# State-space stage: silus of two units grouped, clamped exponents in two banks, output product in halves

### What is the reference?

```python
xn = _layernorm(x)
proj = hidden_states @ in_proj_w              # gate, hbc, dt
y = depthwise_conv(hbc, conv_w, K=4); hbc = silu(y + conv_b)
...
dt = softplus(dt + dt_bias); cum = cumsum(dt * A)
diff = cum[:, :, :, None, :] - cum[:, :, None, :, :]
decay = exp(where(i >= j, diff, -inf))
scores = einsum('bcihn,bcjhn->bcijh', C_c, B_c) * decay * dt_c
Y_diag = einsum('bcijh,bcjhp->bcihp', scores, x_c)
...                                            # states, recurrence over chunks, Y_off
yh = Y_diag + Y_off + D_param * x
hidden = yh * silu(gate)
hidden = hidden * rsqrt(mean(hidden**2) + EPS) * norm_w
s = hidden @ out_proj_w
```

### Which lines change?

- ScalarE does the silus of two units (two gates, two convolutions) together, in every second slot.
- The mask matmul (`pick`, `later`) goes. The differences of both heads come from matmuls over 10 rows each, at rows 0 and 32, into two banks of `pd`; ScalarE clamps both with one Relu and takes both exponents with one Exp, and VectorE makes both scores with one multiplication.
- The output projection of two units is done in two halves, in successive slots, in one bank; VectorE adds each half.
- The first weights of the stage are loaded and split in the stage before.
- The lists of stages have a new order on each engine; the rows of cumulated decay come in four transfers a unit instead of two.

```diff
+            sp.wait_ge(w_lo_done, DYN + KT)
+            sp.dma_start(first_raw[:, :], w_xg[0:2].rearrange("e p n -> p e n")).then_inc(first_in, 16)
...
+            def first_high():
+                act.wait_ge(first_in, 16)
+                act.wait_ge(w_lo_done, DYN + KT)
+                act.activation(first_hi_w[:, :], first_raw[:, :], ACT.Copy).then_inc(first_hi, 1)
...
+            def first_low():
+                dve.wait_ge(first_hi, 1)
+                dve.tensor_tensor(first_lo_w[:, :], first_raw[:, :], first_hi_w[:, :].bitcast(F32), ALU.subtract)\
+                   .then_inc(first_lo, 1)
...
-        w_raw = sb("w_raw", [P, 2, KT, 2 * P])
-        w_hi = sb("w_hi", [P, 2, KT, 2 * P], F32R)
-        w_lo = sb("w_lo", [P, 2, KT, 2 * P], F32R)
+        w_raw, w_hi, w_lo = (w[:, :].rearrange("p (e k n) -> p e k n", e=2, k=KT) for w in first_w)
...
-        own = sb("own", [P, 2, 2, P], F32R)
-        other = sb("other", [P, 2, 2, SEQ], F32R)
+        own = sb("own", [P, 2, P], F32R)
+        other = sb("other", [P, 2, CPB, P], F32R)
         flags = sb("flags", [P, CPB, P])
-        later = sb("later", [P, CPB, P], F32R)
-        pick = sb("pick", [P, P], F32R)
...
-        h_hi, h_lo = sb("h_hi", [P, 2, SEQ], F32R), sb("h_lo", [P, 2, SEQ], F32R)
+        h_hi, h_lo = sb("h_hi", [P, R, SEQ], F32R), sb("h_lo", [P, R, SEQ], F32R)
         sq = sb("sq", [P, 2, SEQ])
-        px, pg, pt, pyd, ps, pd = (pb(n) for n in ("px", "pg", "pt", "pyd", "ps", "pd"))
-        po = pb("po", CPB * DM)
+        px, pg, pt, pyd, ps, po = (pb(n) for n in ("px", "pg", "pt", "pyd", "ps", "po"))
+        pd = pb("pd", (2, SEQ))
...
             def cum_rows(k, j):
                 r, b, pair = j % 2, j // 2, 2 * k + j % 2
-                if isinstance(k, int) and k == 0 and j < 2:
-                    sp.wait_ge(rows_set, 9)
-                wait(sp, d_ready, 2 * (N(k, j) - 2))
-                heads = rows_d[bass.ds(2 * pair, 2), b, :, :]
-                sp.dma_start(other[0:2, r, :, :].bitcast(F32), heads.rearrange("e s t -> s e t")).then_inc(other_in[r], 16)
-                sp.dma_start(own[2:2 + 2 * CPB, r, :, :].bitcast(F32), heads.rearrange("e s (c t) -> (s c) e t", t=P)).then_inc(own_in[r], 16)
+                if first(k) and j < 2:
+                    sp.wait_ge(flags_done, FLAGS)
+                wait(sp, d_ready, N(k, j) - 2)
+                for e in range(2):
+                    head = rows_d[bass.ds(2 * pair + e, 1), b, :, :]
+                    sp.dma_start(other[RG * e:RG * e + 2, r, :, :].rearrange("s c t -> s (c t)").bitcast(F32),
+                                 head.rearrange("e s t -> (e s) t")).then_inc(other_in[r], 16)
+                    sp.dma_start(own[RG * e + 2:RG * e + 2 + 2 * CPB, r, :].bitcast(F32),
+                                 head.rearrange("e s (c t) -> (e s c) t", t=P)).then_inc(own_in[r], 16)
...
-            def decay_difference(k, j, e):
+            def differences(k, j):
                 n, r = N(k, j), j % 2
-                pe.wait_ge(own_in[r], 16 * (4 * k + j // 2 + 1))
-                pe.wait_ge(other_in[r], 16 * (4 * k + j // 2 + 1))
-                wait(pe, m_ready, 2 * (n - 1) + e)
-                if e == 0:
-                    pe.matmul(pd[:, :], pick[:, :], later[:, :, :].rearrange("p c t -> p (c t)"), start=True, stop=False)
-                pe.matmul(pd[:, :], own[:, r, e, :], other[:, r, e, :], start=(e == 1), stop=True).then_inc(d_ready, 1)
-
-            def difference_first(k, j):
-                decay_difference(k, j, 0)
-
-            def difference_second(k, j):
-                decay_difference(k, j, 1)
+                if first(k) and j == 0:
+                    pe.wait_ge(own_set, 2)
+                pe.wait_ge(own_in[r], 32 * (4 * k + j // 2 + 1))
+                pe.wait_ge(other_in[r], 32 * (4 * k + j // 2 + 1))
+                wait(pe, m_ready, n - 1)
+                for e in range(2):
+                    rows = slice(RG * e, RG * e + 2 + 2 * CPB)
+                    last = pe.matmul(pd[:, e, :], own[rows, r, :], other[rows, r, :, :].rearrange("s c t -> s (c t)"),
+                                     start=True, stop=True)
+                last.then_inc(d_ready, 1)
...
-            def project_out(k, j):
-                n, e = N(k, j), j % 2
-                if j == 0:
+            def project_half(k, j, half):
+                if j == 1 and half == 0:
                     pe.wait_ge(wo_ready, k + 1)
-                pe.wait_ge(h_lo_done, n)
-                if e == 0:
-                    wait(pe, oacc_done, BATCH * k + j // 2)
-
-
-                for c in range(CPB):
-                    cs = slice(c * P, (c + 1) * P)
-                    last = split_matmuls(pe, po[:, c * DM:(c + 1) * DM], [h_hi[:, j % 2, cs]], [h_lo[:, j % 2, cs]],
-                                         [wo_hi[:, e, :]], [wo_lo[:, e, :]], seeded=(e == 1 or c % 2 == 1), more=(e == 0))
+                if half == 0:
+                    pe.wait_ge(h_lo_done, N(k, j))
+                wait(pe, oacc_done, halves_of(k, j, half) - 1)
+                for i in range(2):
+                    cs = slice((2 * half + i) * P, (2 * half + i + 1) * P)
+                    for e in range(2):
+                        u = (j - 1 + e) % R
+                        last = split_matmuls(pe, po[:, i * DM:(i + 1) * DM], [h_hi[:, u, cs]], [h_lo[:, u, cs]],
+                                             [wo_hi[:, e, :]], [wo_lo[:, e, :]], seeded=(i + e > 0), more=(e == 0))
                 last.then_inc(out_done, 1)
...
-            pipeline(pe, (project_x, 0), (difference_first, 2), (y_off, 4), (project_gate, 0), (states, 3), (transposes, 2),
-                     (difference_second, 2), (project_out, 6), (y_diag, 3))
+            def project_first(k, j):
+                project_half(k, j, 0)
+
+            def project_second(k, j):
+                project_half(k, j, 1)
+
+            pipeline(pe, (project_x, 0), (project_gate, 0), (differences, 2), (y_off, 4), (odd(project_second), 7),
+                     (odd(project_first), 6), (states, 3), (transposes, 2), (y_diag, 3))
...
-            def decay(k, j, e):
-                act.wait_ge(d_ready, 2 * N(k, j) - 1 + e)
-                if e == 1:
-                    act.activation(pd[:, :], pd[:, :], ACT.Relu).then_inc(relu_done, 1)
-                    act.wait_ge(relu_done, N(k, j))
-                act.activation(pd[:, :], pd[:, :], ACT.Exp, scale=(1.0, -1.0)[e]).then_inc(exp_done, 1)
-
-            def decay_first(k, j):
-                decay(k, j, 0)
-
-            def decay_second(k, j):
-                decay(k, j, 1)
+            def clamp(k, j):
+                act.wait_ge(d_ready, N(k, j))
+                act.activation(pd[:, :, :], pd[:, :, :], ACT.Relu).then_inc(relu_done, 1)
+
+            def decay(k, j):
+                act.wait_ge(relu_done, N(k, j))
+                act.activation(pd[:, :, :], pd[:, :, :], ACT.Exp, scale=-1.0).then_inc(exp_done, 1)
...
-            pipeline(act, (decay_first, 2), (split_high, -1), (out_weights_high, 0), (conv_first, 0), (squares, 6),
-                     (h_high, 5), (first_state, 3), (decay_second, 2), (gate, 0), (conv_silu, 1))
+            pipeline(act, (odd(gate), 1), (even(conv_silu), 2), (odd(conv_silu), 1), (h_high, 5), (even(gate), 0),
+                     (conv_first, 0), (clamp, 2), (split_high, -1), (decay, 2), (squares, 6), (out_weights_high, 0),
+                     (first_state, 3))
...
-            def scores(k, j, e):
+            def scores(k, j):
                 c = j // 2 * CPB
-                dve.wait_ge(exp_done, 2 * N(k, j) - 1 + e)
+                dve.wait_ge(exp_done, N(k, j))
                 wait(dve, yd_done, N(k, j) - R)
-                dve.scalar_tensor_tensor(m_t[:, j % R, e, :], pd[:, :], 1.0,
-                                         cb_m[:, c:c + CPB, :].rearrange("p c i -> p (c i)"), ALU.min, ALU.mult)\
-                   .then_inc(m_ready, 1)
-
-            def scores_first(k, j):
-                scores(k, j, 0)
-
-            def scores_second(k, j):
-                scores(k, j, 1)
+                dve.tensor_tensor(m_t[:, j % R, :, :], pd[:, :, :],
+                                  cb_m[:, c:c + CPB, :].rearrange("p c i -> p (c i)").unsqueeze(1).broadcast_to([P, 2, SEQ]),
+                                  ALU.mult).then_inc(m_ready, 1)
...
-            def add_out(k, j):
-                if j % 2 == 0:
-                    return
-                if isinstance(k, int) and k == 0 and j == 1:
-                    dve.wait_ge(zeroed, 2)
-                dve.wait_ge(out_done, N(k, j))
-                b = j // 2
-                acc = out_acc[:, b * CPB:(b + 1) * CPB, :].rearrange("p c d -> p (c d)")
+            def add_half(k, j, half):
+                if first(k) and j == 1 and half == 0:
+                    dve.wait_ge(zeroed, 1)
+                dve.wait_ge(out_done, halves_of(k, j, half))
+                c = j // 2 * CPB + 2 * half
```

(168 more changed lines are left out.)

### What does the profiler show before the change?

One profiled execution on the slowest core, in us unless ns is written; L12 is line 12 of the kernel. 1 busy time (PEld: TensorE's weight loads), 2 busy tenths in 40 slices (PEclk: granted clock), 3 DMA queues, 4 the chain that ended last, 5 costly groups with the idle time before them and its releaser, 6 DMA issues. The chain is left out here.

```text
span 1870.9 us, 40963 instructions
## 1 busy us (share of the span) xinstructions
PE 1650.9 (88%) x11559; PEld 1387.5 (74%) x11559; DVE 1375.9 (74%) x3089; ACT 1412.0 (75%) x2656; POOL 934.1 (50%) x933
## 2 busy tenths in 40 slices
PE   7989599999999999999999999943399999959990
PEld 6878488888888888888888888842266666638880
DVE  6474498899889888998898899855576856734445
ACT  5543399999999999999999999922176867746761
POOL 0000167777677777777776777740122314225663
PEclk9999799999999999999999999975699999989995
DMA  3471211111111111111111111141143333449736
GB/s 121 135 213 46 56 49 36 41 46 46 35 41 46 46 35 41 46 44 35 43 45 40 32 45 36 29 135 49 34 81 84 76 76 84 92 135 317 243 112 224
DMA packets 155555, 148.28 MB, mean 79 GB/s; under 512 B 53191, under 2 KB 137934, under 8 KB 155346
## 3 DMA queue, kind: packets, MB, share of 16 engines
q1 hardware_dynamic: 123058, 101.34, 20.5%
q10 hardware_dynamic: 24016, 26.67, 4.9%
q0 software_dynamic: 8400, 19.29, 2.9%
HBM read 90.79 MB, written 47.91 MB: 74 GB/s over the span
## 5 line engine op out<-in xcount | busy, mean ns | idle before, releaser
L1009 DVE SCALAR_TENSOR_TENSOR ssm_y<-ssm_px,ssm_prm,ssm_y 128x511 f32<-128x511 f32 (+2 forms) x384 | 286.5, 746 | 14.9 <-ACT ssm_y L930 5.9
L1117 POOL TENSOR_TENSOR ssm_h_lo<-ssm_t,ssm_h_hi 128x512 fp32r<-128x512 f32 x128 | 165.7, 1295 | 96.7 <-ACT ssm_h_hi L976 96.7
L1105 POOL TENSOR_TENSOR ssm_t<-ssm_t 128x384 f32<-128x384 f32 x128 | 129.7, 1013 | 130.7 <-DVE ssm_t L1063 130.7
L1027 DVE SCALAR_TENSOR_TENSOR ssm_m_t<-ssm_pd,cb_m 128x512 f32<-128x512 f32 x256 | 175.1, 684 | 12.5 <-ACT ssm_pd L950 11.3
L1587 ACT ACTIVATE at_pe_<-at_sc,at_nm 128x128 f32<-128x128 f32 (+3 forms) x256 | 136.3, 546 | 49.2 <-DVE at_nm L1669 45.7
L950 ACT ACT_TABLE_LOAD x128 | 164.2, 1283 | 2.3
L1123 POOL TENSOR_TENSOR sq_acc<-sq_acc,ssm_sq 128x512 f32<-128x512 f32 x128 | 165.8, 1295 | 0.1
L1111 POOL TENSOR_TENSOR ssm_t<-ssm_t,ssm_sg 128x512 f32<-128x512 f32 x128 | 164.2, 1283 | 0.1
L937 ACT ACT_TABLE_LOAD x126 | 161.7, 1283 | 2.2
L950 ACT ACTIVATE ssm_pd<-ssm_pd 128x512 f32<-128x512 f32 x256 | 149.0, 582 | 8.0 <-PE ssm_pd L852 2.5
L1663 DVE TENSOR_REDUCE at_mx<-at_sc 128x1 f32<-128x128 f32 (+3 forms) x256 | 124.6, 487 | 37.4 <-PE at_sc L1472 35.6
(11 more groups left out here) (345 smaller groups left out, 5129.8 us busy)
## 6 DMA issues: line engine op xcount, KB each, us to landing
ssm_er<-ecum SPq DMA_DIRECT2D x256, 96.0 KB, 2.7
sorted<-blank ACTq DMA_DIRECT2D x1, 12730.0 KB
moe_xr<-sorted SPq DMA_DIRECT2D x23, 536.0 KB
at_stack<-at_split SPq DMA_DIRECT2D x192, 64.0 KB
ssm_w_raw<-in_w_xg SPq DMA_DIRECT2D x16, 512.0 KB, 3.7
moe_pl<-planes SPq DMA_DIRECT2D x32, 256.0 KB, 5.8
ssm_wo_raw<-in_w_out SPq DMA_DIRECT2D x16, 257.0 KB, 3.1
moe_w<-in_f_gate ACTq DMA_DIRECT2D x8, 384.0 KB, 6.4
```

The costliest lines, as they stand in the source:

```text
L1009: dve.scalar_tensor_tensor(y[:, j % 2, i:SEQ], px[:, 0:SEQ - i], prm[:, j, 3 - i:4 - i], y[:, j % 2, i:SEQ], ALU.mult, ALU.add).then_inc(t ...
L1027: dve.scalar_tensor_tensor(m_t[:, j % R, e, :], pd[:, :], 1.0, cb_m[:, c:c + CPB, :].rearrange("p c i -> p (c i)"), ALU.min, ALU.mult)\
L1117: pool.tensor_tensor(h_lo[:, j % 2, :], h[:, j % R, :], h_hi[:, j % 2, :].bitcast(F32), ALU.subtract)\
```

### How long did it take before?

| what | value |
|---|---|
| median of 3 executions | 1875.09 us (1874.92 to 1875.89) |
| profiled execution: time, span | 1872.85 us, 1870.9 us |
| busy in the whole span | PE 1650.9, DVE 1375.9, ACT 1412.0, POOL 934.1 us |
| busy from 700 to 1100 us | PE 400.00, DVE 356.37, ACT 383.88, POOL 285.58 us |
| granted TensorE clock from 700 to 1100 us | 1.00 |
| units in those 400 us | 51 |

### Faster or slower?

The edit cost 1.1% of the run time.

The changed kernel takes 1894.67 us (median of 4 executions, 1893.83 to 1897.83) against 1875.01 us before: 19.7 us slower, ratio 1.0108 with a 95% interval of 1.0091 to 1.0126. The forecast was 62 us faster.

The account below looks back on a forecast made before the run. The prediction took TensorE to set the pace, with a loop through VectorE beside it, at 7.4 us a unit: about 55 us off, 9 off at the beginning, 1 to 2 added at the end, about -62 us: 1813 us, 8 in 10 between 1785 and 1845.

Parts of the forecast that it names:

- the slower side: State-space stage: ScalarE's heavy slots delay exponents and scores, a unit takes 8.3 us, kernel about 1923 us; chance of slower 0.06.
- 7.4 us a unit for TensorE: Steady state-space stage: TensorE needs 7.2 to 7.5 us, taken as 7.4 instead of 7.84; about 55 us off over 126 units.
- the beginning: Start of the state-space stage: with the weights ready, the first matmul starts some 9 us earlier than 208.58 us.
- the end: End of the state-space stage: the last half of the output costs 1 to 2 us more.
- The part that was forecast for removal: TensorE, each unit: the mask matmul goes, 0.23 us; the two head matmuls side by side cost 0.24 to 0.47 us.
- the forecast's further 0.1 to 0.2 us: TensorE, each unit: fewer changes between kinds of matmul save an estimated 0.1 to 0.2 us.
- ScalarE's relief: ScalarE, each unit: loses one of two table loads (1.28 us), gains about half a microsecond of clamping, drops to about 6.8 us.
- The loop through VectorE: Beside TensorE, each unit: projection, gate, differences, states' product, off-diagonal term, then taps freeing x's bank; estimated 7.1 to 7.4 us.

### Why was the prediction wrong?

**Why the kernel became slower: a wait that the forecast didn't look for.** The forecast took the new lists of stages as given and asked only what each engine has to do. VectorE's new list begins with the low part of the next weights, which needs ScalarE's high part, and that had moved behind ScalarE's clamp. So in two units of eight VectorE idled, 20.8 us in 400 us, and the off-diagonal term and the taps behind it came late; only when they have read their banks may TensorE write the states' product and the next projection there. These two units took 8.70 and 9.54 us instead of 7.82 us. With nothing changed but ScalarE making the high part first in its slot, the kernel took 1865.69 us instead of 1894.67 us: 29 us, more than the whole loss of 19.7 us. The forecast had even priced the slower side by another mechanism (heavy slots of ScalarE delay the exponents, 8.3 us in every unit); that one fell: what a slot with four silus did was lengthen this wait (2.28 us there, 1.02 us in the other slot), and the loss went with the heavy slots still there, and with the grouping undone as well, so that no slot is heavy, the kernel took 1863.25 us, no clear difference.

**The term that failed in the sum, and the larger part of the miss: 7.4 us a unit for TensorE.** The measured time lay 82 us above the forecast of 1813 us; the wait is 29 us of that, and the unit is, as an estimate, 0.42 us x 126, about 53 us (the beginning and the end, below, go 10 us one way and about 5 us the other). Units that don't stall take 7.82 us, not 7.4 us, against 7.84 to 7.90 us before; so even without the wait the loop gained nothing (997.4 us for 127 units, 993.6 us before). The part that was forecast for removal did go: the mask matmul (0.23 us) and two separate heads (0.24 and 0.32 us) became one pair that runs side by side, 0.43 us from its start to the next matmul, within the 0.24 to 0.47 us of the forecast and 0.36 us less than the 0.79 us before. But the forecast's further 0.1 to 0.2 us, for fewer changes between kinds of matmul, was an estimate without a row behind it, and it had the wrong sign: from start to start, what stands behind the pair and the transposes took about 0.35 us more. The pair works on 10 rows between matmuls over 128 rows, and neither its weights nor those of the product behind it are loaded ahead any more: in every unit these two loads wait 0.36 and 0.24 us, where before they were hidden. From the last gate matmul to the first output product went 1.45 us; with the high part first and 128 rows for each head, one behind the other, it was 1.28 us, and the unit fell from 7.82 to 7.67 us and the kernel from 1865.69 to 1854.97 us. So here the two matmuls side by side cost more than two in a row. The Trainium skill, "TensorEngine Tiling (Array Packing)", section "Tiling Modes", says that a change of the tiling mode drains the engine. The trace agrees in so far as the two weight loads at the change wait 0.36 and 0.24 us; that a drain is what they wait for, no run shows. A further 0.18 us went where the 64-column product `pyd` (scores times x) now follows the transposes at once (0.53 us from the one's start to the other's, 0.35 us before to what followed them), and 0.05 us in the output products; this is read from the traces and wasn't tried. Together these gave the saving back. Even with full rows a unit took 7.67 us, still 0.27 us above the forecast.

**ScalarE's relief: right in size, worth nothing.** The forecast was 6.8 us a unit; with the wait gone ScalarE was busy 336.45 of 400 us, 6.6 us a unit. With the groups undone it was busy 395.23 us, and the kernel took 1863.25 us instead of 1865.69 us: TensorE set the pace either way.

**The loop through VectorE** (projection, gate, differences, states' product, off-diagonal term, taps) was estimated at 7.1 to 7.4 us; the lengths given for it add up to 7.05 to 7.25 us. It lay under TensorE's own 7.8 us and set nothing in the units that don't stall, so the estimate wasn't tested.

**The beginning: more than forecast.** Forecast were 9 us; the first projection came 19.0 us earlier. Of these, 8.1 us came from the stage ahead, whose last output product began at 183.9 instead of 191.9 us: two waits of TensorE ahead of the transposes of the matrix B (6.9 us in total) are gone, and the granted clock between 20 and 40 us is 1.00 instead of 0.80 and 0.86. The change also runs stages of that part, these transposes among them, one step later, which the forecast left out; what each is worth wasn't tried. The remaining 10.9 us are the weights' load and split, against the 9 us forecast for them.

**The end: more than forecast.** Forecast were 1 to 2 us; from the last projection to the last output product go 41.7 us instead of 35.4 us, 6.3 us more. The last halves come one slot later, and TensorE waits among them for VectorE's additions (1.6 us, none before) and for GpSimd's low part (2.8 us, 3.6 us before). The granted clock in the last 25 us up to the last output product was 0.80, against 0.99 before. What each is worth wasn't tried.

### What carries over to other kernels?

When a change reorders the lists of several engines, price the new order before the work: for each stage that moved to the front of a list, find its producer and look at what that producer now stands behind, above all for stages that run in only some units, since an average over units hides them. When a matmul uses fewer rows than its neighbours, count the weight loads that then don't run ahead, not only its own columns: here there were two, 0.16 us a unit in all. Time taken off an engine that is busy 96% of a stretch bought nothing here while another one issued without a gap.

### What did the runs show of the hardware?

- Two matmuls of 10 rows at rows 0 and 32, into two banks, ran at the same time (0.50 us for both, 0.49 us each), and yet two of 128 rows in a row were cheaper in their place, by 0.16 us a unit.
- A switch of ScalarE's function table cost the load's 1.28 us and next to nothing more: in the changed kernel the copy before it ended at 907.34 us, the load began at 907.36 us, and the Exp behind it began at 908.65 us.
